# Attention with causal mask: where the split parts are stored, who masks, and when heads are turned

### Which function is being tuned?

```python
q = qkv[..., :2 * Hx].reshape(Bx, 2 * NQ, Sx, HD)          # 32 query heads of 8
k = qkv[..., 2 * Hx:2 * Hx + G].reshape(Bx, NKV, Sx, HD)   # 8 key heads of 8
v = qkv[..., 2 * Hx + G:].reshape(Bx, NKV, Sx, HD)
...
scores = jnp.einsum('bhqd,bhkd->bhqk', q, k) / math.sqrt(HD)
causal = jnp.tril(jnp.ones((Sx, Sx), dtype=bool))
scores = jnp.where(causal, scores, -jnp.inf)
aw = jax.nn.softmax(scores, axis=-1)
```

### What was edited?

The stores of the parts are rewritten: each piece covers all channels of one kv head (256 bytes in a row), the projection stage stores the first two heads alone, and the sync engine stores the others during the attention, four heads ahead of use. The parts' tile lives on into the attention, with zeros for four heads past the end, and the stores of ones for such heads fall away. The queries are loaded in runs of 64 elements. GpSimd writes zeros over the future keys in the exponentials with `affine_select`, on 128 x 256 elements for each diagonal tile, and the mask matmuls of the scores are gone (those of the maxima stay). The five turning copies, which stood together at unit 10, stand at units 1, 2, 4, 5 and 6. The copies of the outputs come one unit earlier.

```diff
+AHEAD = 4
+FIRST = 2
+MOVES = 9
+
+def move_q(eng, d, parts, kv, ct, signal):
+    for part in range(3):
+        dst = d["q1"][part, :, bass.ds(kv, 1), ct * 16 * P:(ct + 1) * 16 * P]
+        eng.dma_start(dst.rearrange("e o (c t) -> c e (o t)", t=P), parts[:, ct, part, bass.ds(kv * P, P)]
+                      ).then_inc(signal, 16)
+
+def move_k(eng, d, parts, kv, signal):
+    for part in range(3):
+        dst = d["k1"][part, :, bass.ds(kv, 1), :]
+        eng.dma_start(dst.rearrange("e o (c t) -> c e (o t)", t=P), parts[0:NK1 * HD, 2, part, bass.ds(kv * P, P)]
+                      ).then_inc(signal, 16)
...
@@ stage_project1, sync engine (ScalarE the same for kv head 1)
-            n = 0
             for ct in range(2):
                 sp.wait_ge(split_done, ct + 1)
-                n += store_q(sp, ct, range(0, 8), stored)
+                move_q(sp, d, parts, 0, ct, stored)
             sp.wait_ge(split_done, 3)
-            n += store_k(sp, range(0, 4), stored)
-            sp.wait_ge(stored, 16 * n)
+            move_k(sp, d, parts, 0, stored)
+            sp.wait_ge(stored, 16 * MOVES)
...
@@ stage_attention1, sync engine
-                    heads = bass.ds(kv * QPK + 2 * half, PAIRS)
-                    n += load_packed(sp, qh[halves[half], slot % 2], d["q1"][:, :, heads, :], QPART1, loaded[slot])
+                    heads = d["q1"][:, :, bass.ds(kv, 1), :].rearrange("a e o (c x) -> a e (o c) x", x=P)
+                    n += load_packed(sp, qh[halves[half], slot % 2], heads[:, :, :, 64 * half:64 * half + 64], QPART1,
+                                     loaded[slot])
...
             load(0, 0)
             load(1, 1)
+            for kv in range(FIRST, AHEAD):
+                for ct in range(2):
+                    move_q(sp, d, parts, kv, ct, moved[kv % 2])
+                move_k(sp, d, parts, kv, moved[kv % 2])
+            sp.wait_ge(turned, 5)
+            sp.wait_ge(moved[0], 16 * MOVES)
+            load(2, 2)
             sp.wait_ge(rows_ready, 1)
             load_rows(0, 0)
...
-                    sp.wait_ge(qk_done, kv * UNITS + 1)
-                    load(kv + 2, (s + 2) % 4)
                     sp.wait_ge(out_copied, 2 * kv + 1)
                     store(QPK * kv + 1, 0)
+                    sp.wait_ge(turned, 5 * kv + 10)
+                    sp.wait_ge(moved[(s + 1) % 2], 16 * MOVES * (2 * i + (s + 3) // 2))
+                    load(kv + 3, (s + 3) % 4)
+                    for ct in range(2):
+                        move_q(sp, d, parts, kv + AHEAD, ct, moved[s % 2])
+                    move_k(sp, d, parts, kv + AHEAD, moved[s % 2])
...
@@ stage_attention1, GpSimd
-                        if a == 10:
-                            pool.wait_ge(loaded[(s + 2) % 4], 16 * NLOAD * (i + 1 + (1 if s >= 2 else 0)))
+                        if a in HEADS_AT:
+                            if a == HEADS_AT[0]:
+                                pool.wait_ge(loaded[(s + 2) % 4], 16 * NLOAD * (i + 1 + (1 if s >= 2 else 0)))
+                                pool.sem_inc(pool_begun, 1)
+                            turn_piece((s + 2) % 4, HEADS_AT.index(a))
+                        if hidden_parts(a):
+                            pool.wait_ge(exp_done, kv * UNITS + a + 3 + UNITS)
                             pool.sem_inc(pool_begun, 1)
-                            turn_heads((s + 2) % 4)
+                        for J, c, at in hidden_parts(a):
+                            part = pr[:, (UNITS * s + a) % PRU, :, at:at + P].rearrange("p e (c t) -> p e c t", t=4)
+                            pool.affine_select(part, part, [[0, 2], [1, 32], [32, 4]], ALU.is_ge, 0.0, base=0,
+                                               channel_multiplier=-1).then_inc(masked, 1)
...
@@ stage_attention1, TensorE
-                for J, c, at in hidden_parts(a):
-                    for e in range(2):
-                        pe.matmul(ps[:, 2 * (a % 2) + e, at:at + P], identb[:], negmask[:, 0, :], start=first, stop=True,
-                                  skip_group_check=True)
...
                 pe.wait_ge(exp_done, kv * UNITS + last + 3 + UNITS)
+                pe.wait_ge(masked, kv * HIDDEN + hidden_until(last) + HIDDEN)
...
@@ stage_attention1, ScalarE
-                        if a == 4:
+                        if a == 3:
                             copy_out(2 * kv, 0, kv)
-                        elif a == 15:
+                        elif a == 14:
                             copy_out(2 * kv + 1, 1, kv)
```

More of the change, by code:

```diff
@@ L1076, in _ @@
             sp.dma_start(d["ones1"], ones[0:1, :]).then_inc(stored, 16)
[L1078 to L1084, removed]
+            sp.wait_ge(stored, 16)
         @block.vector
@@ L1091, in _, with stage_project1 @@
             dve.tensor_copy(negmask[:], m[:])
-def stage_project1(nc, d, xnT, vaug):
+AHEAD = 4
[11 more added lines that the diff above has]
+                      ).then_inc(signal, 16)
+def stage_project1(nc, d, xnT, vaug, parts):
     with Stage(nc, "proj1") as st:
         w = st.sb("w", [P, 2 * D + 2 * NK1 * HD])
-        parts = st.sb("parts", [P, 3, 3, T], BF16)
         r0, r1, r2 = st.sb("r0", [P, 3, T]), st.sb("r1", [P, T]), st.sb("r2", [P, T])
@@ L1111, in stage_project1 @@
         NV = NK1 * HD
[L1113 to L1129, removed]
         @block.sync
@@ L1177, in _ @@
                     k += 1
-            n = 0
             for ct in range(2):
                 act.wait_ge(split_done, ct + 1)
-                n += store_q(act, ct, range(8, 16), copied)
+                move_q(act, d, parts, 1, ct, copied)
             act.wait_ge(split_done, 3)
-            n += store_k(act, range(4, 8), copied)
-            act.wait_ge(copied, 16 * n)
+            move_k(act, d, parts, 1, copied)
+            act.wait_ge(copied, 16 * MOVES)
         @block.vector
@@ L1189, in _ @@
             dve.memset(vaug[:], 1.0).then_inc(ones_ready, 1)
+            dve.memset(parts[:, :, :, T:], 0.0)
             for j, rows in enumerate((P, P, NV)):
                 dve.wait_ge(mm_used, NC * (j + 1))
-                split_parts(link, dve, r0[0:rows, j, :], parts[0:rows, j, 0, :], parts[0:rows, j, 1, :],
-                            parts[0:rows, j, 2, :], r1[0:rows, :], r2[0:rows, :])
+                split_parts(link, dve, r0[0:rows, j, :], parts[0:rows, j, 0, 0:T], parts[0:rows, j, 1, 0:T],
+                            parts[0:rows, j, 2, 0:T], r1[0:rows, :], r2[0:rows, :])
                 dve.sem_inc(split_done, 1)
@@ L1215 @@
 LEAD_STEPS = 8
+HEADS_AT = (1, 2, 4, 5, 6)
 PAIRS = 2
@@ L1265, in hidden_parts, with hidden_until @@
     return [(J, c, at) for J, c, at in PAIR_UNITS[a % 11] if J % 2 == c]
+HIDDEN = sum(len(hidden_parts(a)) for a in range(UNITS))
+def hidden_until(last):
+    return sum(len(hidden_parts(a)) for a in range(last + 1))
 def group_of(a):
@@ L1294, in unit_index, with stage_attention1 @@
     return pos if pos < STEP_POS[T_STEP] else pos - 1
-def stage_attention1(nc, d, vaug, ident, identb, negmask):
+def stage_attention1(nc, d, vaug, parts, ident, identb, negmask):
     NKH = B * NK1
@@ L1303, in stage_attention1 @@
     with Stage(nc, "attn1") as st:
-        qh = st.sb("qh", [P, 2, PAIRS, S], BF16)
+        qh = st.sb("qh", [P, 2, 32, PAIRS * 32], BF16)
         kp = st.sb("kp", [P, 2, S], BF16)
@@ L1323, in stage_attention1 @@
         pv_done, out_copied, begun = st.sem("pv_done"), st.sem("out_copied"), st.sem("begun")
-        pool_begun = st.sem("pool_begun")
+        pool_begun, masked = st.sem("pool_begun"), st.sem("masked")
+        moved = [st.sem("moved0"), st.sem("moved1")]
         block = st.block()
@@ L1378, in _, with turn_keys, turn_queries, turn_piece @@
             for slot in range(4):
-                sp.wait_ge(loaded[slot], 16 * NLOAD * (NKH // 4 + (1 if slot < 2 else 0)))
+                sp.wait_ge(loaded[slot], 16 * NLOAD * (NKH // 4 + (1 if slot < 3 else 0)))
+            for x in range(2):
+                sp.wait_ge(moved[x], 16 * MOVES * (NKH + AHEAD - FIRST) // 2)
         @block.gpsimd
         def _(pool):
-            def turn_heads(slot):
+            def turn_keys(slot):
                 pool.tensor_copy(kh[:, slot, :].rearrange("p (j t c) -> p j t c", t=16, c=8),
[L1386 to L1391, removed]
+                                 kp[:, slot % 2, :].rearrange("p (c j t) -> p j t c", c=8, t=16)).then_inc(turned, 1)
+            def turn_queries(slot, p, c):
+                src = qh[:, slot % 2, :, :].rearrange("p c (h m o t) -> p h o m c t", h=2, o=2, t=4)
+                pool.tensor_copy(qt[:, slot, p, c * 4:c * 4 + 4, :].rearrange("p m (c t) -> p m c t", t=4),
+                                 src[:, p, c]).then_inc(turned, 1)
+            def turn_piece(slot, i):
+                if i == 0:
+                    turn_keys(slot)
+                else:
+                    turn_queries(slot, (i - 1) // 2, (i - 1) % 2)
             def copy_values(kv, slot):
@@ L1403, in _ @@
```

(21 more changed lines are left out.)

### What did one profiled run look like?

One profiled execution on the slowest core, in us unless ns is written; L12 is line 12 of the kernel. 1 busy time (PEld: TensorE's weight loads), 2 busy tenths in 40 slices (PEclk: granted clock), 3 DMA queues, 4 the chain that ended last, 5 costly groups with the idle time before them and its releaser, 6 DMA issues. The chain is left out here.

```text
span 3870.2 us, 73056 instructions
## 1 busy us (share of the span) xinstructions
PE 3113.8 (80%) x24437; PEld 1669.6 (43%) x24437; DVE 2241.5 (58%) x3754; ACT 2093.1 (54%) x3805; POOL 1068.2 (28%) x967
## 2 busy tenths in 40 slices
PE   2787885279505999991999999999999999999997
PEld 1332331123201333331565566556556556655653
DVE  6888886732415777775555555555554554555553
ACT  1477775012201666660666666666666666666664
POOL 0000000024102111111554344344344434434540
PEclk7689778589755999995999999999999999999998
DMA  5221113034271111114111111111111111111111
GB/s 192 86 76 59 64 63 102 1 82 107 43 37 22 26 25 25 25 25 125 41 52 33 46 37 48 40 44 47 30 50 38 47 40 40 51 30 50 41 34 40
DMA packets 191919, 199.74 MB, mean 52 GB/s; under 512 B 113781, under 2 KB 120581, under 8 KB 186794
## 3 DMA queue, kind: packets, MB, share of 16 engines
q1 hardware_dynamic: 154218, 193.05, 18.1%
q10 hardware_dynamic: 37344, 1.97, 1.0%
HBM read 99.64 MB, written 28.97 MB: 33 GB/s over the span
## 5 line engine op out<-in xcount | busy, mean ns | idle before, releaser
L2398 POOL TENSOR_TENSOR tr_t<-tr_t 128x512 f32<-128x512 f32 x384 | 488.4, 1272 | 705.8 <-DVE tr_t L2242 705.8
L2405 POOL TENSOR_TENSOR tr_nq<-tr_t,tr_rn 128x512 f32<-128x512 f32 x384 | 392.2, 1043 | 395.2 <-ACT tr_rn L2138 395.2
L1610 DVE TENSOR_REDUCE attn_mp<-attn_ps 128x1 f32<-128x512 f32 (+3 forms) x660 | 395.6, 657 | 163.7 <-PE attn_ps L1461 86.5
L2103 ACT ACTIVATE tr_pr<-tr_ps 128x768 f32<-128x768 f32 x264 | 213.9, 810 | 375.1 <-PE tr_ps L1925 374.8
L2241 DVE TENSOR_TENSOR tr_t<-tr_ps,tr_tab 128x512 f32<-128x512 f32 x384 | 263.4, 686 | 242.7 <-ACT tr_sq L2112 242.6
L1940 PE MATMUL tr_ps<-tr_w,tr_xs 128*128 128x512 f32 x768 | 371.2, 605 | 32.1 <-DVE tr_xs L2269 27.9
L1572 ACT ACTIVATE attn_pr<-attn_ps 128x768 f32<-128x768 f32 (+2 forms) x352 | 300.9, 870 | 168.4 <-PE attn_ps L1494 165.5
L2251 DVE TENSOR_TENSOR tr_o<-tr_ps,tr_rd 128x384 f32<-128x384 f32 (+1 forms) x264 | 144.1, 546 | 427.8 <-ACT tr_rd L2128 426.9
L684 DVE TENSOR_REDUCE attn_mcol<-attn_ps 128x1 f32<-128x512 f32 x548 | 358.1, 683 | 46.3 <-PE attn_ps L529 36.7
L668 ACT ACTIVATE attn_pr<-attn_ps 128x512 f32<-128x512 f32 x512 | 272.7, 600 | 88.6 <-DVE attn_ps L706 69.0
L1925 PE MATMUL tr_ps<-tr_qT,tr_kT 64*128 64x96 f32 (+1 forms) x4224 | 300.9, 282 | 0.0
(11 more groups left out here) (260 smaller groups left out, 4947.3 us busy)
## 6 DMA issues: line engine op xcount, KB each, us to landing
tr_v<-tr_va SPq DMA_DIRECT2D x144, 192.0 KB, 2.5
attn_ka<-scratch_kp SPq DMA_DIRECT2D x72, 294.0 KB
tr_v<-tr_va SPq DMA_DIRECT2D x144, 128.0 KB, 2.4
moe_cb<-scratch_combineT SPq DMA_DIRECT2D x32, 512.0 KB
tr_w<-in_w_half SPq DMA_DIRECT2D x12, 1024.0 KB
tr_v<-tr_va SPq DMA_DIRECT2D x48, 256.0 KB, 2.4
scratch_kp<-proj_parts SPq DMA_DIRECT2D x36, 256.0 KB
attn_km<-scratch_kp SPq DMA_DIRECT2D x72, 98.0 KB
```

The lines of the kernel that those rows point to most:

```text
L1610: dve.tensor_reduce(dst, src, AX.X, ALU.max).then_inc(maxed, 1)
L2398: pool.tensor_tensor(t12[:, slot, i, 0, :], t12[:, slot, i, 0, :], t12[:, slot, i, 1, :], ALU.add).then_inc(summed, 1)
L2405: pool.tensor_tensor(nq[:, slot, i, :].rearrange("p (h e) -> p h e", e=DH), t12[:, slot, i, 0, :].rearrange("p (h e) -> p h e", e=DH), rn[ ...
```

### How fast was the old version?

| | us |
|---|---|
| median of three runs | 3863.41 (3859.98 to 3866.43) |
| the profiled execution | 3872.14 |
| its span in the trace | 3870.2 |
| TensorE busy | 3113.8 (80%) |
| VectorE busy | 2241.5 (58%) |
| ScalarE busy | 2093.1 (54%) |
| GpSimd busy | 1068.2 (28%) |

### Did it help?

Faster: a run takes 3.0% less time than it did.

The changed kernel took 3747.37 us, median of four runs (3746.45 to 3755.21), beside 3864.92 us before, also of four runs: ratio 0.9697, 95% interval 0.9672 to 0.9721. Its profiled execution spans 3753.5 us, against 3870.2.

A forecast was written before the change was run, and what follows sets the result against it. The prediction took DMA to bound the stretch before the attention and TensorE the attention itself. Its sum was 3863 - 91 - 3 - 55 + 5 = 3719 us, range 3692 to 3758.

The forecast's parts named there:

- Stores off the path: Before the attention: about 91 us less by storing only two kv heads there, some 3 us more for ten stores of ones.
- Slower start of the attention: At the attention's start: the queries' loads now come in 128-byte pieces, charged at 5 us.
- 3.4 us a head from masks and copies: In the attention: mask matmuls gone and output copies earlier were to save 3.4 us a head, 55 us over 16 heads.
- nothing would be given back inside a head: In each attention head: 3.4 us was taken as what arrives, with no charge for queued loads in the sum.
- the way to a loss: In the attention: small loads and moved stores delay the maxima's rows, heads stretch to about 38 us, 3870 us; slower 0.02.
- The split of the 3.4 us: In each attention head: mask matmuls hold the scores back 3.5 us; the earlier output copy was counted at half a microsecond.
- GpSimd has room: In the attention: GpSimd was busy 17%, so sixteen selects a head should fit, as the values are wanted units later.
- VectorE no wall yet: In the attention: VectorE needs about 23 us a head, so it was not expected to set the pace yet.

### Why was the prediction right, and which step of it failed?

The forecast was 3719 us, 144 less than before; the kernel took 3747.4 us, inside the stated range, with a fifth of the gain missing. The main cause of the gain is the one that was named: the split parts are no longer all stored before the attention may begin. With the new storing alone, and everything else as before, the kernel took 3775.0 us against 3866.4, that is 91 of the 117.5 us.

- **Stores off the path, 94 us.** Right. From the masks stage to the start of the attention the time fell from 145.6 to 49.8 us, 95.8 us less. The attention now begins 5 us after the last split, as had been read from when the splits end.
- **Slower start of the attention by the queries' loads in small pieces, 5 us charged.** Right in kind, too large: 2.6 us.
- **3.4 us a head from masks and copies.** This is what these two give (TensorE without its mask matmuls, the output copied a unit earlier), but the kernel as changed did not get it: 31.21 us a head fell to 29.78. With the loads of the maxima's rows issued ahead of the nine moved stores a head takes 27.83 us, 3.4 less than before, and the kernel 3722.5 us.
- **The step that failed: that nothing would be given back inside a head.** The nine stores moved into the attention take the sync engine about 7 us of issue a head, and the loads of the maxima's rows stood behind them. I had the queue only as the way to a loss, with a head stretched to 38 us by the moving of small pieces, and left it out of the sum without a price. The true form is smaller: rows ready at 1313.7 us were issued at 1317.3, and TensorE waited 30.2 us over the attention, 1.9 us a head. After such a wait its clock also fell: the mean granted clock over 400 us was 0.96, and 0.99 once the waits were gone. Putting the stores behind these loads gave back 24.9 us of the 28 that the forecast lacked. It was the order of issue, not the load of the DMA engines, which were 21% busy in both orders. With the storing alone the stores stood in the same place, and TensorE waited for the rows 0.4 us in 400: the wait came when masks and copies made the head shorter.
- **The split of the 3.4 us was mis-sized in both terms.** The masks were taken at 3.5 us of TensorE's order and discounted only a little. With the rows' loads first, putting the mask matmuls back added 29.6 us, 1.9 a head: without them TensorE has 3.2 us less work, but idles 1.3 us more, waiting for VectorE to reduce the maxima (1.8 us a head with selects, 0.5 with mask matmuls). The copies were taken at half a microsecond, though the trace of the kernel before had two waits of TensorE for them in a head, 0.34 and 0.90 us; putting them one unit later added 24.3 us, 1.5 a head, which is these two waits and a little more. The two errors cancelled, and that the sum of 3.4 came out is luck.
- **GpSimd has room.** Right. Without any masking of the scores the kernel took 3723.8 us, against 3722.5 with the selects on GpSimd: the selects cost nothing that can be measured.
- **VectorE no wall yet.** Only nearly right: with selects and the rows' loads first VectorE is busy 326 of 400 us, and TensorE's waits for it took back part of what the masks gave.

That these waits are for VectorE is read from the trace; no run took work off VectorE, and how much more banks for the maxima would win stays open. So does what the spread of the turning does by itself.

### What carries over to other kernels?

When transfers are moved from ahead of a loop into it, count the issuing engine's time for each turn of the loop and look at what stands behind them in that engine's program: a small transfer that the next step waits for must be issued first. The wait may show only when the loop is made shorter in the same change. A stage that ends by waiting for all of its stores is worth a look even beside a long loop, as here it gave nearly four fifths of the gain. Work taken off the busiest engine is worth its share only as far as the next waits let it; a wait for another engine inside that engine's order can be worth more than it shows.

### What did the runs show of the hardware that was not expected?

- A GpSimd select over 128 x 256 f32 in SBUF takes 874 ns, 3.4 ns a column, while the turning copy of 128 x 512 bf16 takes 615 ns.
- The sync engine issues stores of 128 pieces of 256 bytes at one every 0.79 us (4.71 us for six) and loads of maxima rows, 2 KB each, at one every 0.71 us (2.84 us for four), but loads of the keys, of 16 to 48 KB, at one every 0.38 us (1.15 us for three): the time of issue does not go by bytes. Changing only the order of issue took TensorE's wait for the small loads away. The Trainium skill, "DMA: Bandwidth & Descriptors", section "Queues, rings and completion order", has descriptors consumed in ring order on each DMA engine, though a later one may finish its write first; no run here tells that rule apart from the order of issue.
- With the storing alone, loads in pieces of 128 bytes and the moved stores raised the DMA engines' share in the attention from 10% to 19%, and a head was still as long as before, 31.01 us against 31.21.
- A wait of TensorE can cost more than its own length. Its granted clock was 1.00 up to a wait of 2.1 us and 0.53 and 0.62 in the two windows of 2 us behind it. Taking such waits out of the heads cut TensorE's busy time for the same matmuls from 26.0 to 25.4 us a head.
